# Both bias products of a half batch in front of its down products

## The edit

The bias products leave `down` and stand in a function of their own, called once per half batch in front of the two tiles' down products. The bias of the half's first tile now starts the accumulation in the bank, and the last down product of the second tile ends it; the wait for the bank moves with the bias.

```diff
+            def down_bias(b, h, e):
+
+                if later(b, 1):
+                    pe.wait_ge(z_ready, (b - 1) * 2 + h + 1)
+                for i in range(2):
+                    mm(ps_o[h][:, i * P:(i + 1) * P], ones[0:PARTS, :], b2_parts[:, bass.ds(e[2 * h + i] * P, P)],
+                       start=(i == 0), stop=False)
+
             def down(b, q, s, e):
                 pe.wait_ge(hidden_ready, b * BT + s + 1)
                 h, i = s // 2, s % 2
-                if i == 0 and later(b, 1):
-                    pe.wait_ge(z_ready, (b - 1) * 2 + h + 1)
                 for c in range(FC):
-                    mm(ps_o[h][:, i * P:(i + 1) * P], hidden[q % 2][:, s, c, :],
-                             w2_sb[:, bass.ds(e * (FC * P) + c * P, P)], start=(c == 0), stop=False)
-                ins = mm(ps_o[h][:, i * P:(i + 1) * P], ones[0:PARTS, :], b2_parts[:, bass.ds(e * P, P)],
-                         start=False, stop=True)
+                    ins = mm(ps_o[h][:, i * P:(i + 1) * P], hidden[q % 2][:, s, c, :],
+                             w2_sb[:, bass.ds(e * (FC * P) + c * P, P)], start=False, stop=(i == 1 and c == FC - 1))
                 if i == 1:
                     ins.then_inc(down_product, 1)
...
                     if h == 1 and exists(b + 2):
                         transpose_batch(b + 2, (q + 2) % NB, turn + (q + 2) // NB)
+                    down_bias(b, h, e)
                     for s in range(2 * h, 2 * h + 2):
                         down(b, q, s, e[s])
```

## The computation

```python
scores = xt @ gate_w
ew, ei = jax.lax.top_k(scores, K)            # K = 2 of E = 8
...
h = jax.nn.gelu(jnp.einsum('td,edf->etf', xt, w1) + b1[:, None, :], approximate=False)
o = jnp.einsum('etf,efd->etd', h, w2) + b2[:, None, :]
y = _layernorm(xt[None, :, :] + o, ln_g[:, None, :], ln_b[:, None, :])
out = jnp.einsum('et,etd->td', wE, y)
```

## The kernel as it stood

| what | before |
|---|---|
| median of 3 runs | 272.19 us (270.71 to 273.31) |
| span of the profiled execution | 270.1 us |
| TensorE matmul (PE) busy | 222.5 us (82%) |
| TensorE weight load (PEld) busy | 168.6 us (62%) |
| VectorE (DVE) busy | 173.5 us (64%) |
| ScalarE (ACT) busy | 137.2 us (51%) |
| GpSimd (POOL) busy | 140.7 us (52%) |
| chain that ended last | PE 52%, DVE 26%, issue 7%, POOL 6%, DMA 4%, ACT 3% |

### One profiled run, no edit

One profiled execution on the slowest core, in us unless ns is written; L12 is line 12 of the kernel. 1 busy time (PEld: TensorE's weight loads), 2 busy tenths in 40 slices (PEclk: granted clock), 3 DMA queues, 4 the chain that ended last, 5 costly groups with the idle time before them and its releaser, 6 DMA issues.

```text
span 270.1 us, 5572 instructions
## 1 busy us (share of the span) xinstructions
PE 222.5 (82%) x1314; PEld 168.6 (62%) x1317; DVE 173.5 (64%) x913; ACT 137.2 (51%) x404; POOL 140.7 (52%) x179
## 2 busy tenths in 40 slices
PE   3999989988799647479999999999999939996530
PEld 2467865766656335467888888888888824454420
DVE  1235538688623989773987666766666780199994
ACT  2243214766341406549766777677767400064863
POOL 8000000677777477777777777777777776000000
PEclk9999999999689975659999999999999977999995
DMA  5990000111111011634434334333341110780224
GB/s 156 296 302 20 0 0 1 32 50 54 59 49 49 32 50 52 154 101 128 101 94 124 92 92 107 109 98 83 99 118 35 51 49 21 289 343 1 78 78 157
DMA packets 22377, 25.66 MB, mean 95 GB/s; under 512 B 4389, under 2 KB 16570, under 8 KB 22349
## 3 DMA queue, kind: packets, MB, share of 16 engines
q1 hardware_dynamic: 17958, 16.84, 21.6%
q0 software_dynamic: 4352, 8.50, 9.4%
q10 hardware_dynamic: 38, 0.01, 0.0%
HBM read 14.15 MB, written 11.71 MB: 96 GB/s over the span
## 4 chain that ended last, share of the span: by engine, by line
PE 52%; DVE 26%; issue 7%; POOL 6%; DMA 4%; ACT 3%; POOLq 1%; DVEq 0%; SPq 0%; ACTq 0%
PE bank L723 11%; PE bank L733 10%; POOL y_rows L1545 6%; PE bank L473 3%; PE bank L735 3%; PE bank L453 3%; PE bank L454 3%; DVE st L1441 2%; PE bank L523 2%; DVE by_token L1432 2%; PE bank L706 2%; PE bank L516 2%; PE bank L467 2%; PE bank L546 2%; PE bank L446 2%
## 5 line engine op out<-in xcount | busy, mean ns | idle before, releaser
L1537 POOL DMA_INDIRECT buckets<-pay,dest x64 | 63.8, 997 | 65.2 <-ACT pay L830 47.3
L1545 POOL DMA_INDIRECT y_rows<-powers_then_yb,row_ids x72 | 71.4, 991 | 22.0 <-issue 17.7
L733 PE MATMUL bank<-w_sb,hidden 128*128 x288 | 47.9, 289 | 0.4 <-DVE z1T L1369 0.4
L929 ACT ACTIVATE hidden<-bank,bcol 128x128 f32<-128x128 f32 x144 | 41.0, 373 | 10.4 <-PE bank L723 8.1
L723 PE MATMUL bank<-xbT,x_tok 128*128 128x128 f32 x288 | 43.1, 296 | 1.5 <-ACT xbT L911 0.9
L733 PEld LDWEIGHTS bank<-w_sb,hidden 128*128 128x128 f32 x288 | 37.7, 191 | 3.1 <-issue 0.6
L723 PEld LDWEIGHTS bank<-xbT,x_tok 128*128 128x128 f32 x288 | 36.4, 199 | 4.2 <-ACT xbT L911 1.3
L919 ACT ACTIVATE x_tok<-w_sb 128x256 f32 x72 | 26.3, 432 | 2.3 <-issue 2.3
L1381 DVE SCALAR_TENSOR_TENSOR powers_then_yb<-z1T,powers_then_yb,gbc 128x128 f32<-128x128 f32 x72 | 22.1, 348 | 5.2 <-DVE powers_then_yb L1377 0.3
L1369 DVE TENSOR_TENSOR z1T<-bank,gates_then_xb 128x256 f32<-128x256 f32 x36 | 15.1, 420 | 11.4 <-PE bank L735 11.1
L830 ACT ACTIVATE pay<-z,nb,tmp 128x128 f32<-128x128 f32 x32 | 13.1, 485 | 16.1 <-DVE nb L1146 16.1
(11 more groups left out here) (187 smaller groups left out, 400.6 us busy)
## 6 DMA issues: line engine op xcount, KB each, us to landing
gates_then_xb<-buckets SPq DMA_DIRECT2D x72, 64.5 KB
by_token<-y_rows SPq DMA_DIRECT2D x8, 520.0 KB, 6.7
x_tok<-in_L_attn_x_dram SPq DMA_DIRECT2D x8, 256.0 KB, 5.1
out_dram<-out_rows SPq DMA_DIRECT2D x8, 256.0 KB, 2.5
y_rows<-powers_then_yb,row_ids POOLq DMA_INDIRECT x72
w_sb<-in_L_ffn_w_dram SPq DMA_DIRECT2D x1, 1024.0 KB
buckets<-pay,dest POOLq DMA_INDIRECT x64, 2.3
buckets<-pad SPq DMA_DIRECT2D x9, 64.5 KB
```

The source lines that it names most:

```text
L733: mm(ps_o[h][:, i * P:(i + 1) * P], hidden[q % 2][:, s, c, :], w2_sb[:, bass.ds(e * (FC * P) + c * P, P)], start=(c == 0), stop=False)
L929: ins = f(hidden[q % 2][:, s, c, :], ps_hid[(q % 2) * 2 + s // 2][:, at:at + P], ACT.Gelu, bias=bcol[:, bass.ds(e[s] * FC + BIAS_ROW + c, 1)])
L1537: pool.indirect_dma_start(buckets, bass.IndirectOffsetOnAxis(ap=dest[:, k, t:t + 1], axis=0), pay[k][:, t, :], None).then_inc(scattered[g ...
L1545: pool.indirect_dma_start(y_rows, bass.IndirectOffsetOnAxis(ap=row_ids[q][:, s:s + 1], axis=0), yb[q][:, s, :], None, bounds_check=TOKENS ...
```

## A guess before measuring

The prediction took GpSimd's train of scatters to set the end, with VectorE's scaling pacing the tail. TensorE's saving lay off that path, so the terms summed to 0 us: 272.2 us, range 270.5 to 273.6 us.

## Measured

Run time went up by 0.92%.

The changed kernel takes 274.22 us (median of 9 runs, 272.34 to 275.08), the kernel before 271.91 us (median of 9, 270.45 to 273.31). The ratio is 1.0092, with a 95% interval of 1.0060 to 1.0124, and the medians lie 2.3 us apart. A ratio here is estimated from the runs of both kernels and is not exactly the quotient of the two medians. The profiled execution took 273.01 us, with a span of 271.2 us against 270.1 us.

A forecast was written before the change was run, and what follows sets the result against it.

The forecast's parts named there:

- GpSimd's scatters pace the expert stage: In the expert stage, 72 scatters of 991 ns, in steps of 1.30 us, leave no room for a data wait.
- denser work beside them would lengthen the scatters: In the expert stage, 0.05 us more on each of 72 scatters would give 275.8 us; slower by over 1%: 0.06.
- TensorE's saving: In the expert stage, 0.1 to 0.2 us in each of 36 halves, 3.6 to 7.2 us of TensorE time.
- the one on the tail: Behind the last scatter, TensorE's first sums may start earlier, but VectorE's scaling of landed rows sets the pace; sum 0 us.

## Looking back

### Why the prediction was wrong

The forecast was no change, 272.2 us (270.5 to 273.6 us); the changed kernel took 274.22 us, 0.92% more than the kernel before. That this is still within 1%, to which the forecast gave a chance of 0.87, is luck: the loss has a cause that it did not consider.

The main cause of the outcome: the change makes TensorE finish its part of the expert stage about 9 us sooner, nothing can use that time, and the idle stretch that it leaves in front of the sums of the scattered rows (7.89 us) lets TensorE's clock fall to 1.2 GHz. The first sums of the rows that land then take 2.08 us in place of 1.13 us, VectorE, which needs them for its statistics, waits for them, the clock falls again ahead of the last sums, and the stage from the landing of the rows to VectorE's last statistics takes 27.77 us in place of 25.23 us. With 32 products of zeros put into that stretch the changed kernel took 271.55 us, a ratio of 0.9997 to the kernel before. The kernel before, with its expert stage untouched but with eight products of its early sums (those that need no scattered row) left out, so that TensorE idles for 7.19 us at the same place, took 274.82 us, a ratio of 1.0100.

Point by point:

- That GpSimd's scatters pace the expert stage held. The 72 scatters took 92.02 us from first to last before and 92.04 us after: the faster TensorE did not shorten them.
- That denser work beside them would lengthen the scatters, given as the strongest way to a slower kernel, did not happen: the mean was 991 ns in both.
- TensorE's saving was sized too small. The prediction took 0.1 to 0.2 us from each half batch: one group of passes less that is 0.10 us slower for standing behind a bias, and a cheaper second bias. The trace shows 5.42 us a batch before and 4.83 us after, 0.30 us a half: the eight down passes take 1.00 us in place of 1.18 us and the two biases 0.21 us in place of 0.32 us. (The up products no longer follow a bias. In one half of a batch this makes them 0.10 us faster, and the four transposes, which now stand in front of a bias, take 0.53 us in place of 0.44 us; in the other half the up products themselves stand in front of the bias and take 0.99 us as before. So a group of passes costs 0.1 us more on either side of a bias, where the prediction counted it behind one only.) By itself this would have changed nothing; it makes the idle stretch longer.
- The step that failed is the one on the tail: that VectorE's scaling of the landed rows sets the pace there, whatever TensorE did before, and that the sum is therefore 0. For the kernel before this reads its chain of waits rightly: behind the landing the chain goes from VectorE's scaling (1.66 us from 241.05 us) straight to its statistics (from 242.83 us). In the changed kernel it goes through TensorE's sums, at 237.60 us and again at 254.86 us. The prediction gave TensorE's clock no term, and took TensorE's early sums as work that may end at any time. Their end at 238.9 us, right at the first landed sums, left no idle stretch in which the clock could fall, and VectorE had little to spare: in the kernel before the last sums ended at 259.00 us (257.95 + 1.05) and VectorE took them up at 259.04 us. With the sums at half clock it waited 0.86 us for them in the first round, and 1.14 and 0.42 us in the last.
- The evidence stood in the kernel before. The windows of its trace show the granted clock at 0.92 in 218 to 220 us and at 0.50 in 220 to 222 us, after TensorE had stopped at 217.9 us, and the first pair of early sums took 2.07 us at that level against 1.02 us later. The idle stretch was there already, in front of work that could wait; the change moved the early sums forward by some 9 us and left a second one in front of work that could not. The rows of the kernel before, its windows first (stretch, length, busy time of PE, PEld, DVE, ACT and POOL, granted clock, DMA share, GB/s):

```profile
218.00:220.00 2.00, 0.00 (x0) 0.00 (x0) 1.79 (x9) 0.00 (x0) 1.39 (x3) 0.92 0.10 33
220.00:222.00 2.00, 0.00 (x0) 0.00 (x0) 1.79 (x8) 0.00 (x0) 1.70 (x2) 0.50 0.20 67
```

```profile
223.44 2.07 PE L780 MATMUL bank<-pay,cat 128*128 128x512 f32 x2 [0.47 <-ACT wET L976]
...
226.76 1.02 PE L780 MATMUL bank<-pay,cat 128*128 128x512 f32 x2
```

The Trainium skill, on the page "TensorE: Matmul & The Clock Gate", section "What's actually happening", says that the throttled state is the default and that activity releases it, with 1.2 and 2.4 GHz as the two levels. This case's traces agree: 0.50 and 1.00 are the levels seen, and zeros multiplied in the idle stretch kept the granted clock at 1.00. The same section of the Trainium skill puts the ramp penalty, what a kernel loses while its clock is still low, below 1% of a typical span; here the sums that began at the lower level cost 0.92% (0.60 to 1.24%), which is the whole effect of the change.

### What to carry to other kernels

Before an engine's work is shortened off the critical path, look at what that engine does next on it: a TensorE that is done early may, as here, come to the last stage at half clock. Read the granted clock in windows around each long wait of TensorE, and count work that ends just when the next stage needs the engine as useful, even if nothing waits for its result. Where such a gap can't be avoided, products of zeros added to a bank that is still being summed cost no time here and gave the loss back (ratio 0.9997 in place of 1.0092).

### What the runs showed of the hardware

- Products with an all-zero streamed operand held the clock: 32 bfloat16 products of 128x512 took 7.07 us, the granted clock stayed at 1.00 through them, and the first pair of float32 passes behind them took 1.12 us, not 2.08 us.
- A gap of 2.4 to 2.8 us between products was enough for the clock to fall in some cases and not in others: at the 2.77 us gap ahead of the last sums it fell in the changed kernel (0.66 on average in 254 to 256 us, 0.50 in 256 to 258 us), and in the kernel before it kept 1.00 through a gap of the same length.
- Less work was slower: without eight float32 products of 128x512, which took about 0.86 us each, the kernel before took 1.0% longer.
- A bfloat16 bias product of three rows between float32 products costs more than its own time: four passes behind it took 0.64 us, and 0.54 us behind another float32 product; four transposes ahead of it took 0.53 us, and 0.44 us ahead of a float32 product. Moving the biases together took 0.59 us from a batch of 5.42 us.
